# Thirteen more places for dealt work in the conv stage, the third attention and the experts

### Which function is being tuned?

```python
h = _L0_tok_ref(x, ...)                       # depthwise conv, stride 2, norm over channels and positions, PReLU
h = h + _L0_attn_ref(_layernorm(h), ...)      # 8-head strictly causal attention
h = h + _L0_ffn_ref(_layernorm(h), ...)       # product keys, then causal attention on looked-up k and v
h = h + _L1_attn_ref(_layernorm(h), ...)      # Taylor attention: features 1, q, q x q; no softmax
h = h + _L1_ffn_ref(_layernorm(h), ...)       # 16 experts, top 2
```

```python
kv_scores, indices = _pk(x, Wq_pk, pk_keys)   # top 16 of 16 x 16 candidates
k = jnp.einsum('bnhk,bnhkd->bnhd', kv_scores, keys_table[ind])
v = jnp.einsum('bnhk,bnhkd->bnhd', kv_scores, values_table[ind])
```

### What was edited?

`CONV_SLOTS` goes from 3 to 8, `TAYLOR_SLOTS` (third attention) from 7 to 10 and `EXPERT_SLOTS` from 7 to 12; on each engine calls of `fill()` are added to match. On VectorE they stand between the steps of the stages' chains; on TensorE and ScalarE mostly several stand together. A wait in the search of the top experts is counted from a stored number, since a place now lies in front of it.

```diff
-F_SLOTS, TAYLOR_SLOTS, EXPERT_SLOTS, CONV_SLOTS, A_SLOTS, SCORE_SLOTS, SPARE_SLOTS = 28, 7, 7, 3, 30, 2, 40
+F_SLOTS, TAYLOR_SLOTS, EXPERT_SLOTS, CONV_SLOTS, A_SLOTS, SCORE_SLOTS, SPARE_SLOTS = 28, 10, 12, 8, 30, 2, 40
...
             def conv_stage():
-                fill()
+                fills(4)
                 need("conv_ready")
                 full("dve", pe.matmul(bank("dve")[0:C, 0:2], mean_of_c[:, :], cmom[:, :], start=True, stop=True))
-                fill()
+                fills(3)
                 need("conv_ready")
...
-                fill()
-                fill()
+                fills(5)
                 need("phi_ready")
...
                 full("dve", ins)
+                fills(2)
                 for q in range(NEXP // QUAD):
...
                 full("dve", ins)
-                fill()
+                fills(4)
...
             def conv_stage():
-                fill()
-                fill()
+                fills(5)
                 std_of(call[:, 3:4], call[:, 2:3], eps_conv[:, 0:1])
-                fill()
+                fills(3)
...
                 for k in range(1, TAPS):
+                    if k % 2:
+                        fill()
                     after()
...
                 signal("taps_done")
+                fill()
                 step(dve.bn_stats(cstat[:, :], conv))
...
                 signal("var_ready")
+                fill()
                 need("std_ready")
...
                 step(dve.tensor_scalar(conv, conv, call[:, 6:7], call[:, 7:8], ALU.mult, ALU.add))
+                fill()
                 after()
...
                 for first, phi in ((H, phi_k), (0, phi_q)):
+                    fill()
                     step(dve.memset(phi[:, :, :, PHI - 1:], 1.0))
                     for i in range(NT):
+                        if first == 0 and i == 2:
+                            fill()
                         v = QK[:, i, first:first + H, :]
...
                     step(dve.max(lead[:, i, :], logits[:, i, :]))
-                for i in range(NT):
-                    after(steps[0] - NT + 1)
+                found = steps[0]
+                fill()
+                for i in range(NT):
+                    after(found - NT + 1 + i)
                     step(dve.max_index(lead_at[:, i, :], lead[:, i, :], logits[:, i, :]))
                 after()
+                fill()
                 step(dve.tensor_copy(lead_pos[:, :, :], lead_at[:, :, :]))
...
                 step(dve.tensor_tensor(moe[:, :, :], moe[:, :, :], xn_moe[:, :, :], ALU.add))
+                fill()
                 after()
                 layer_stats(moe)
...
+                fill()
                 after()
                 step(dve.tensor_tensor(moe[:, :, :], moe[:, :, :],
                                        Gamma1[:, :].unsqueeze(1).broadcast_to([TP, NT, C]), ALU.mult))
+                fill()
                 after()
```

More of the change, by code:

```diff
@@ L460, in wait, with fills @@
                 pe.sem_inc(pe_passed, 1)
+            def fills(n):
+                for _ in range(n):
+                    fill()
             def begin(*flags):
```

### Where does the old version spend its time?

The page is one execution under the profiler, slowest core; times in us unless marked ns, Lnnn a source line. Parts: engine busy times, 40 slices in busy tenths (PEclk is TensorE's granted clock), DMA queues, the critical chain, the costliest instruction groups (busy, mean ns, idle before and its releaser), DMA issues.

```text
span 7723.3 us, 117214 instructions
## 1 busy us (share of the span) xinstructions
PE 5201.3 (67%) x29424; PEld 3387.0 (44%) x29424; DVE 3927.0 (51%) x17836; ACT 2189.9 (28%) x5626; POOL 4501.4 (58%) x4643
## 2 busy tenths in 40 slices
PE   5546766677676767767677677767767677675757
PEld 3324444445344444544445344444444445353435
DVE  3653564545555454564545555454564545555222
ACT  2213223232232323223232232323223232231312
POOL 0176666466665656666566665656666566666770
PEclk6567777677777767777777777767777777787775
DMA  0022112121221212222121221212212121222220
GB/s 17 14 63 58 52 51 55 42 56 51 55 56 45 56 46 55 53 52 56 43 55 51 55 56 45 55 45 55 53 51 56 43 56 50 54 54 55 63 62 7
DMA packets 235475, 385.15 MB, mean 50 GB/s; under 512 B 92561, under 2 KB 159698, under 8 KB 234773
## 3 DMA queue, kind: packets, MB, share of 16 engines
q0 software_dynamic: 147456, 302.28, 15.4%
q1 hardware_dynamic: 83022, 72.79, 3.3%
q10 hardware_dynamic: 4296, 1.74, 0.1%
HBM read 374.95 MB, written 1.54 MB: 49 GB/s over the span
## 4 chain that ended last, share of the span: by engine, by line
PE 41%; DVE 27%; POOL 13%; issue 12%; ACT 3%; DMA 1%; DVEq 1%; ACTq 0%; POOLq 0%
POOL rows L446 13%; PE act_bank L643 4%; PE acc_bank L565 4%; PE act_bank L602 3%; PE dve_bank L662 3%; DVE Wt L1167 3%; PE act_bank L812 2%; PE dve_bank L824 2%; PE act_bank L690 2%; PE act_bank L653 2%; DVE top_at L1234 2%; PE act_bank L535 2%; PE dve_bank L785 2%; PE act_bank L536 2%; PE d_bank L545 2%
## 5 line engine op out<-in xcount | busy, mean ns | idle before, releaser
L446 POOL DMA_INDIRECT rows<-in_kv_table,index x4608 | 4489.5, 974 | 3040.9 <-PE act_bank L602 1496.6
L1167 DVE SCALAR_TENSOR_TENSOR Wt<-d_bank,expS 128x375 f32<-128x375 f32 x1024 | 557.3, 546 | 1245.1 <-PE d_bank L545 905.4
L565 PE MATMUL acc_bank<-Wt,table 128*128 128x375 f32 x2048 | 1063.1, 609 | 72.4 <-DVE Wt L1167 38.4
L1463 DVE TENSOR_REDUCE negmax<-act_bank 125x1 f32<-125x125 f32 (+2 forms) x768 | 316.4, 412 | 1383.6 <-PE act_bank L645 1358.1
L602 PE MATMUL act_bank<-rows,octet_w 128*32 128x128 f32 x9216 | 441.0, 343 | 806.6 <-DMA rows<-in_kv_table,index 744.0
L979 ACT ACTIVATE probs<-act_bank,negmax 125x125 f32<-125x125 f32 (+2 forms) x768 | 360.5, 469 | 1673.4 <-DVE negmax L1463 1570.5
L643 PE MATMUL act_bank<-QKT 64*125 64x125 f32 (+2 forms) x1536 | 659.8, 517 | 252.9 <-ACT probs L979 219.0
L602 PEld LDWEIGHTS act_bank<-rows,octet_w 128*32 128x32 f32 x9216 | 314.4, 135 | 947.9 <-issue 942.2
L892 ACT ACTIVATE expS<-act_bank 128x375 f32<-128x375 f32 x1024 | 492.7, 483 | 571.9 <-PE act_bank L536 564.3
L565 PEld LDWEIGHTS acc_bank<-Wt,table 128*128 128x128 f32 x2048 | 470.9, 247 | 198.0 <-issue 162.1
L643 PEld LDWEIGHTS act_bank<-QKT 64*125 64x125 f32 x1536 | 275.9, 225 | 635.9 <-issue 621.6
(11 more groups left out here) (280 smaller groups left out, 8053.1 us busy)
## 6 DMA issues: line engine op xcount, KB each, us to landing
rows<-in_kv_table,index POOLq DMA_INDIRECT x4608
table<-in_dense_table SPq DMA_DIRECT2D x516, 128.0 KB
xpad<-in_x SPq DMA_DIRECT2D x16, 187.5 KB, 3.3
out<-outb SPq DMA_DIRECT2D x16, 93.8 KB
W<-in_w ACTq DMA_DIRECT2D x2, 512.0 KB
Wq<-in_wq ACTq DMA_DIRECT2D x1, 128.0 KB
Wk<-in_wk ACTq DMA_DIRECT2D x1, 128.0 KB
Wv<-in_wv ACTq DMA_DIRECT2D x1, 128.0 KB
```

Source lines behind the costliest of these rows:

```text
L446: pool.indirect_dma_start(rows[:, n % RING, k, :], None, kv_table, bass.IndirectOffsetOnAxis(index[:, tile, at:at + 1], 0)).then_inc(lande ...
L565: pe.matmul(acc_bank[:, 0:T], table[:, at["tab"], c % GROUP, :], Wt[:, c % W_RING, :], start=(l == 0), stop=(l == CHUNKS - 1)).then_inc(se ...
L1167: dve.scalar_tensor_tensor(Wt[:, c % W_RING, :], d_bank[c % D_BANKS][:, 0:T], TOPK + 0.5, expS[:, c % E_RING, :], ALU.is_gt, ALU.mult).the ...
```

### How fast was the old version?

| | before |
|---|---|
| time, median of 3 | 7723.55 us (7718.65 to 7726.87) |
| profiled execution | 7725.06 us, its span 7723.3 us |
| TensorE matmul busy | 5201.3 us (67%) |
| VectorE busy | 3927.0 us (51%) |
| ScalarE busy | 2189.9 us (28%) |
| GpSimd busy | 4501.4 us (58%) |
| chain that ended last | PE 41%, DVE 27%, POOL 13%, issue 12%, ACT 3% |
| mean granted TensorE clock | 0.723 of full speed |

### Did it help?

The kernel now needs 4.0% less time.

The changed kernel takes 7420.98 us (7389.52 to 7442.16, four runs), the kernel before beside it 7725.21 us: a ratio of 0.960, 95% interval 0.956 to 0.964, or 304 us less. The profiled execution has a span of 7433.2 us, where before had 7723.3 us. No instruction of the stages went: VectorE is busy 3927.7 us (3927.0 before) and the matmul count is 29424 in both.

What follows compares the result with a forecast made beforehand. TensorE and GpSimd were taken to wait for each other in turn; thirteen full iterations by 35 us give 455 us, less a fifth, with zero net for moved chain work: 7360 us, 8 times in 10 between 7170 and 7570.

Steps and rivals of the forecast that it cites:

- That the unit loops wait for GpSimd: In the two unit loops TensorE idles until gathered rows land, 744.0 us in all; GpSimd needs 20 us a sum.
- The size of that term: TensorE's wait for rows in the unit loops: 46.5 us an iteration, of which 35 us would go.
- GpSimd's idle time: In the third attention, experts and conv stage GpSimd stands idle 1496.6 us in all, about 94 us in each of 16 iterations.
- That moved chunks and pieces cost nothing net: VectorE's chains lengthen by some 20 us; unit loops give up the same work, long chains have idle TensorE: zero net.
- The fifth taken off: A fifth subtracted from the 455 us gain of thirteen full iterations, for waits that turn up elsewhere.
- 455 us were counted for the rows: Gain from less waiting for rows in the unit loops: thirteen full iterations by 35 us.
- The other side that the prediction named: Chains are the path, their added 20 us stands in full, unit loops still wait for GpSimd: near 7900 us; slower 0.10.

### Why was the prediction right, and where it was off?

Terms: a gathered sum is 16 row gathers by GpSimd, 18 of them an iteration, through a ring that holds two sums; TensorE waits for rows when they have not landed, and GpSimd waits for a ring place when the ring is full. The unit loops are the first attention and the attention on looked-up rows, the chain stages the third attention, the experts and the conv stage between them. A place is a call of `fill()`, which deals gathered sums, dense chunks of the lookup (with a mask on VectorE) and pieces of the choice of keys (VectorE) between the stages' own steps. Of the loop's iterations 13 are full, and three on each side of them partial.

The main cause: GpSimd issues row gathers at 20 us for a sum, and before the change 8 of the 18 sums were dealt between the conv stage and a deadline in the first attention, by which all must be done, so that TensorE waited for rows there (26.1 us of a full iteration), while GpSimd had stood idle with a full ring from the middle of the conv stage to some 11 us into that attention (23.4 us). Dealing the sums earlier, with no place added and VectorE's work untouched, gave 199 us of the 304 us. With all but the sums moved and the sums left in their old places, the gain was 78 us. Together that is 277 us. The change deals 12 sums ahead of the first attention, where the run with the sums alone dealt 11; the 12th was not tried by itself, and the other 27 us are not put down to one cause.

**That the unit loops wait for GpSimd** was right. The forecast was that TensorE's wait for rows would mostly go; in a full iteration it fell from 34.6 to 14.1 us. Leaving out one gather in eight, with nothing moved, took 413 us off and left the stages between the unit loops as they were. That run had fewer rows to move as well as fewer gathers to issue; the busy times speak for the issuing: while TensorE waited for rows, GpSimd was busy 7.56 us in each 10 us, with 0.3 us between two gathers, and the 16 DMA engines 20 to 22%. The Trainium skill, "Perfetto Trace Analysis", section "What 'DMA-bound' means", lists among such bounds the DMA engines and the engine that issues, whose track is then solid with DMA instructions while descriptors are made. The trace agrees with the second, but for the 0.3 us between two gathers.

**The size of that term was wrong**, and it is the step that failed: 46.5 us of waiting for rows an iteration, of which 35 us would go. 46.5 us was 744.0 us divided by 16 iterations; the 13 full ones had only 34.6 us each, and the other 294 us (744.0 less 13 times 34.6) stood in partial iterations, where they stayed: 478.0 less 13 times 14.1 is 295 us. In the full ones 20.5 us went, not 35. Of that, 18.5 us went in the first attention, which has two sums fewer to wait for. In the attention on looked-up rows the wait fell by 2.0 us only, from 8.5 to 6.5. The prediction put GpSimd's idle time into the chain stages alone; but 32.3 of the 97.4 us of a full iteration lay at the start of that attention, and 30.7 us still do, although the attention got 14.9 us shorter itself.

**That moved chunks and pieces cost nothing net** held in full iterations. The three chain stages grew by 15.2 us together (conv stage 12.0, experts 5.5, third attention less by 2.3), where 20 us were forecast; VectorE is busy 16.2 us longer in them. The unit loops gave back, beyond the wait for rows, 14.4 us (34.9 less 20.5). With everything but the sums moved, a full iteration took 460.6 us, against 463.2 us before. The stages differ: the conv stage has VectorE busy 7.0 us longer and is 12.0 us longer, so its chain pays all of it and more; the experts have VectorE busy 8.7 us longer and are 5.5 us longer, so a third went into time that VectorE had spent idle. What it saved there is waiting for ScalarE (11.0 us before, 4.3 after); its waiting for TensorE grew from 14.5 to 18.2 us. The attention on looked-up rows gives up 9.0 us of VectorE's work and 14.9 us of time.

**The partial iterations** were left out of the sum; they gained 33 us. **The fifth taken off** for other waits has no single counterpart: TensorE's wait for VectorE's mask, 256.8 us where it was 38.4, lies largely in the chain stages (16.0 us of a full iteration) and is counted in the 15.2 us.

So the forecast of 7360 us was 61 us too low: 455 us were counted for the rows where 266 us (13 times 20.5) were there, and the fifth taken off and the partial iterations made up for most of the difference. That the time came out so near is in part luck: two items that were not worked out balanced most of one that was too large. The other side that the prediction named, slower, was that the chains' added time would stand in full while the unit loops went on waiting for GpSimd. Its first half came near for the three stages together (15.2 us of time for 16.2 us of VectorE's work), though by stage only the conv stage paid in full; its second half did not come, as the unit loops got 34.9 us shorter. Its time of 7900 us was also too low for its own terms: 13 times 20 us on top of 7725 us is 7985 us.

### What carries over to other kernels?

Where a helper engine works ahead through a short ring, look for both waits at once: it idles with a full ring in one stage, and its consumer idles for it in another. Then spread its work by the time it takes, not by counting places; with one sum of 20 us fewer to gather behind the conv stage, the first attention took 15.6 us less. An average wait per loop turn has to be taken over turns that are alike: the partial iterations ahead of the full ones and behind them held 294 us of 744 us here.

### What did the runs show of the hardware?

A wait for rows leaves TensorE slow for a while after it. The chain that ended last of the kernel after, late in a first attention (start, us, what):

```profile
3806.75 2.79 DMA rows<-in_kv_table,index
...
3809.68 1.08 PE act_bank L606 x16
...
3818.47 0.31 PE act_bank L539
3818.79 0.31 PE act_bank L540
3819.10 0.32 PE d_bank L549
3819.41 1.09 PE acc_bank L569 x2
...
3821.43 0.16 PE act_bank L539
3821.59 0.16 PE act_bank L540
3821.76 0.16 PE d_bank L549
3821.92 0.63 PE acc_bank L569 x2
```

The same three products of a chunk take 0.31 us each and, 3 us later, 0.16 us. In slices of 10 us the granted clock is 0.50 from 3810 us and 0.99 from 3820 us, the lower and the full level; TensorE had been busy only 1.87 us of the slice from 3800 us, and 10 us of the next, before the clock rose. The Trainium skill, "TensorE: Matmul & The Clock Gate", Part 1, names these levels, 1.2 and 2.4 GHz, with the lower one for an array that has been idle; the trace agrees with the factor of two. In the 13 full iterations of the kernel before, 52 waits for rows were longer than 5 us, in those of the kernel after 24; in the 3 us behind each of them the granted clock was 0.50. The clock is not where the gain lies, though: over the first attention of one full iteration it was 0.75 before the change and 0.73 after. What the slow clock added to each wait was not measured by itself.
